# Half of one step's 1x1 convolution kept for the tail of a fused attention and wavelet kernel, and one gate applied a step later

## What was changed

`convolve` of step 16 is cut in two: its first 4 products stay where they were, its last 4 are kept. They and the 8 products of step 18 make a list of 12 fillers, which TensorE takes in the tail one or a few at a time: one before the turning of the last pixels, two and one around `turn_maps`, two before `spread_sig`, four behind it, two behind the MLP. Before there were 8 in four pairs: behind `turn_last`, before and behind `spread_sig`, and behind the MLP. The split parts of step 18 get buffers of their own (`o_hi_last`, `o_lo_last`), so that those of step 16 live on. Gate 2 is applied by DVE in step 18, behind its folds, where it was applied in step 17; ACT's sums for it come in step 19, and its high and low halves later still. ACT's evictions are interleaved to match, and the loads of y on the queue are reordered: the second one now waits for all attention products.

```diff
@@ -55,7 +55,7 @@
 GATE_AT = {8: 0, 12: 1, 16: 2, S - 1: 3}
 GATE_PIECE_AT = {10: 0, 14: 1, 17: 2}
-HALVES_AT = {12: 0, 16: 1, S - 2: 2}
+HALVES_AT = {12: 0, 16: 1}
 BLOCK = 32
@@ -78,6 +78,7 @@
 GROUP_AT = 14
 THIRD_SPREAD_AT = (2, 4)
 RESULTS = 3
+LATE_FIRST = 4
 Y_SLOTS = 6
 QUARTERS = (2, 3, 0, 1)
 LOWEST = -3.0e38
...
@@ -129,6 +130,8 @@
         unused = sb("unused", [P, 1])
+        with ExitStack() as area:
+            o_hi_last = sb("o_hi_last", [P, CT, POS], F32R, area)
         load_ring = [sb(f"load_ring{k}", [P, TILES, C + 2]) for k in range(2)]
         with ExitStack() as area:
@@ -197,7 +200,10 @@
             sig_all = sb("sig_all", [P, GPX], F32, area)
             o_lo_even = sb("o_lo0", [P, CT, POS], F32R, area)
             o_lo = [o_lo_even, sb("o_lo1", [P, CT, POS], F32R, area)]
-            out2 = [sb(f"out2_{k}", [P, CT, POS], F32, area) for k in (1, 0)][::-1]
+            out2_odd = sb("out2_1", [P, CT, POS], F32, area)
+            with ExitStack() as same:
+                o_lo_last = sb("o_lo_last", [P, CT, POS], F32R, same)
+            out2 = [sb("out2_0", [P, CT, POS], F32, area), out2_odd]
             key_hi = sb("key_hi", [P, TILES, C], F32R, area)
             key_lo = sb("key_lo", [P, TILES, C], F32R, area)
@@ -357,7 +363,7 @@
         def y_slot(u):
             k = u % Y_SLOTS
-            return slot(k) if k < 2 else more_y[k - 2][:]
+            return slot((1, 0)[k // (Y_SLOTS - 1)]) if k in (0, Y_SLOTS - 1) else more_y[k - 1][:]
         def y_rows(u):
             return y_slot(u).rearrange("p (t r) c -> p t r c", t=CT)
...
@@ -417,11 +423,27 @@
         LAST_OWN = S - 2
-        def conv_before(s):
-            return s + 4 * min((s + 1) // 2, OWN - 1)
-
-        def y_before(s):
-            return conv_before(s) + 1 if s < LAST_OWN else conv_before(S)
+        LATE_CONV = LAST_OWN - 2
+
+        def o_hi_of(s):
+            return o_hi_last if s == LAST_OWN else o_hi[s % 2]
+
+        def o_lo_of(s):
+            return o_lo_last if s == LAST_OWN else o_lo[s % 2]
+
+
+        FILLERS = [(LATE_CONV, i) for i in range(LATE_FIRST, 4 * CT)] + [(LAST_OWN, i) for i in range(4 * CT)]
+
+        def conv_before(s, m):
+            if s <= LATE_CONV:
+                return s + 4 * ((s + 1) // 2)
+            return s + 4 * (LATE_CONV // 2) + len(range(m, LATE_FIRST, 2))
+
+
+        def y_before(s, i):
+            if s < LATE_CONV or s == LATE_CONV and i < LATE_FIRST:
+                return conv_before(s, i % 2) + 1 + i // 2
+            return S + 2 * s + i // 2
         CONV_ALL = S + 4 * OWN
...
@@ -534,11 +556,11 @@
                     sp.wait_ge(split_ready[t], max(0, s - 1))
                 sp.dma_start(out2[s % 2][:].rearrange("p t n -> p (t n)"), x_pos[s]).then_inc(pos_loaded[s % 2], 16)
-            def store_y(s):
-                for t in range(CT):
-
-                    for n in range(2):
-                        sp.wait_ge(conv_used[n], y_before(s) + 2 + 2 * t)
+            def store_y(s, first=0, end=CT):
+                for t in range(first, end):
+
+                    for i in range(4 * t + 2, 4 * t + 4):
+                        sp.wait_ge(conv_used[i % 2], y_before(s, i) + 1)
                     sp.dma_start(y_dram[s // 2][:, t * POS:(t + 1) * POS], y_out[t][:]).then_inc(y_stored[t], 16)
@@ -564,8 +586,10 @@
                             load_keys(n + 3)
                         if n + 2 < S:
                             load_pos(n + 2)
-                    if s < LAST_OWN:
+                    if s < LATE_CONV:
                         store_y(s)
+                    elif s == LATE_CONV:
+                        store_y(s, 0, LATE_FIRST // 4)
             def load_y(u):
@@ -576,19 +600,23 @@
             sp.wait_ge(keys_ready, S * PIECES)
             load_y(0)
-            load_y(1)
             for t in range(CT):
                 sp.wait_ge(attn_done[t], S * JC)
+            load_y(1)
             sp.wait_ge(maps_loaded, 32 * GATES)
-            for u in range(2, 4):
-                load_y(u)
+            store_y(LATE_CONV, LATE_FIRST // 4)
+            load_y(2)
             for m in range(CT):
-                sp.wait_ge(conv_done[m], conv_before(S - 1) + 1)
-            for u in range(4, Y_SLOTS):
-                load_y(u)
-            store_y(LAST_OWN)
+                sp.wait_ge(conv_done[m], conv_before(S - 1, m) + 1)
+            load_y(3)
+            store_y(LAST_OWN, 0, 1)
+            load_y(4)
+            store_y(LAST_OWN, 1, 2)
+            for m in range(CT):
+                sp.wait_ge(conv_done[m], CONV_ALL)
+            load_y(Y_SLOTS - 1)
             for u in range(OWN):
                 for t in range(CT):
...
@@ -815,13 +843,13 @@
             def low_out(s):
                 dve.wait_ge(hi_ready, CT * s + 1)
-                dve.tensor_tensor(o_lo[s % 2][:, 0], out2[s % 2][:, 0], o_hi[s % 2][:, 0].bitcast(F32),
+                dve.tensor_tensor(o_lo_of(s)[:, 0], out2[s % 2][:, 0], o_hi_of(s)[:, 0].bitcast(F32),
                                   ALU.subtract).then_inc(split_ready[0], 1)
             def turn_channels(s):
                 for t in range(CT):
-                    dve.wait_ge(conv_used[t], conv_before(s) + 1)
+                    dve.wait_ge(conv_used[t], conv_before(s, t) + 1)
                 dve.wait_ge(chans_folded, 2 * s)
                 dve.transpose(turned_px, fused_of(s)).then_inc(px_turned, 1)
@@ -934,8 +962,10 @@
                 if s == S - 1:
                     sigmoid(SPREAD_GATE)
                     fold_groups(FOLDED - 1)
-                if s in GATE_PIECE_AT:
+                if s in GATE_PIECE_AT and s < S - 3:
                     gate(GATE_PIECE_AT[s])
+                if s == S - 2:
+                    gate(SPREAD_GATE - 1)
                 if s in HALVES_AT:
                     for u in own_of(HALVES_AT[s]):
                         low_half(u)
@@ -943,9 +973,10 @@
             for n in range(2):
                 map_rows(n)
             keep_turned_maps()
+            for u in own_of(SPREAD_GATE - 1):
+                low_half(u)
+            sigmoid(GATES - 1)
             low_half(LATE_OWN)
-            sigmoid(GATES - 1)
-            low_half(LATE_OWN + 1)
             gate_parts(GATES - 1)
             dve.wait_ge(gated, CT * MAXES)
...
@@ -1001,7 +1032,7 @@
                 last.then_inc(haar_done[t], 1)
-            for u in range(LATE_OWN + 2, OWN):
+            for u in range(LATE_OWN + 1, OWN):
                 low_half(u)
...
@@ -1189,14 +1220,17 @@
             def high_out(s):
-                act.wait_ge(conv_done[1], conv_before(max(0, s - 1)))
+                if s == LAST_OWN:
+                    act.wait_ge(keys_ready, (s + 1) * PIECES)
+                else:
+                    act.wait_ge(conv_done[1], conv_before(max(0, s - 1), 1))
                 for t in range(CT):
                     act.wait_ge(attn_used[t], (s + 1) * JC)
-                    act.activation(o_hi[s % 2][:, t], out2[s % 2][:, t], ACT.Copy).then_inc(hi_ready, 1)
+                    act.activation(o_hi_of(s)[:, t], out2[s % 2][:, t], ACT.Copy).then_inc(hi_ready, 1)
             def keep_fused(s, t):
-                act.wait_ge(conv_done[t], conv_before(s) + 1)
+                act.wait_ge(conv_done[t], conv_before(s, t) + 1)
                 if s == S - 1:
                     act.wait_ge(chans_folded, 2 * s)
@@ -1208,7 +1242,7 @@
                     t, n = i // 4, i % 4
                     act.wait_ge(y_stored[t], 16 * (s // 2))
-                    act.wait_ge(conv_done[n % 2], y_before(s) + 1 + 2 * t + n // 2)
+                    act.wait_ge(conv_done[n % 2], y_before(s, i) + 1)
                     act.activation(y_out[t][:, n * PX:(n + 1) * PX], conv_bank[n % 2][:, 0:PX], ACT.Identity,
                                    bias=vec[:, VEC["conv_b"] + t:VEC["conv_b"] + t + 1]).then_inc(conv_used[n % 2], 1)
...
@@ -1312,9 +1346,9 @@
                 if s + 2 < S:
                     high_keys(s + 2)
                 if s in GATE_AT and s + 2 >= S:
+                    for t in range(CT):
+                        add_up(SPREAD_GATE - 1, t)
                     map_exp(GATE_AT[s])
-                if s == S - 2:
-                    sum_and_split(GATE_PIECE_AT[s - 1])
                 if s + 1 < S:
                     high_out(s + 1)
                 if s in range(3, S - 2, 2):
@@ -1327,6 +1361,9 @@
                     keep_fused(s, 0)
                 if s >= S - 2:
                     store_maps(FOLDED - S + s)
+                if s == S - 1:
+                    for u in own_of(SPREAD_GATE - 1):
+                        high_half(u)
                 if s >= 0:
                     keep_fused(s, 1)
                 if s == 1:
@@ -1338,7 +1375,7 @@
                 if s == S - 1:
                     load_maps(GATES - 1)
                 if s >= 0 and own(s) and s < LAST_OWN:
-                    keep_y(s)
+                    keep_y(s, 0, LATE_FIRST if s == LATE_CONV else 4 * CT)
```

(65 more changed lines are left out.)

## What the kernel has to compute

```python
def _L0_conv_ref(x, conv_w, conv_b, gamma):
    v = x.reshape(B, C, N)
    key_sm = softmax(v, axis=1)
    q_sm = softmax(v, axis=2)
    vq = einsum('bcn,bdn->bcd', v, q_sm)
    out = einsum('bcn,bcd->bnd', key_sm, vq).reshape(B, C, H, W)
    out = gamma * out + x
    return einsum('bchw,oc->bohw', out, conv_w) + conv_b[None, :, None, None]

def _L1_conv_ref(x, ...):
    identity = x
    ll, lh, hl, hh = haar_dwt(x)
    fused = relu(bn_eval(conv1x1(concat([ll, lh, hl, hh]), fusion_w, fusion_b), ...))
    sp_map = conv7x7(concat([mean over channels, max over channels]), sa_w)
    spatial_out = sigmoid(sp_map) * fused
    avg_ch, max_ch = mean and max of spatial_out over all pixels
    ch_map = sigmoid(mlp(avg_ch) + mlp(max_ch))
    projected = relu(bn_eval(conv1x1(ch_map * spatial_out, proj_w, proj_b), ...))
    return haar_idwt(four quarters of projected) + identity

x = _L0_conv_ref(x, ...)          # x is (4, 256, 160, 160) float32
return _L1_conv_ref(x, ...)
```

## Where the time went without the edit

| | before |
|---|---|
| median of 3 runs | 724.55 us (724.11 to 725.0) |
| the profiled execution | 726.19 us |
| its slowest core's span (core 0) | 724.4 us |
| spans of all cores | 713.6 to 724.4 us |
| mean granted TensorE clock of all cores | 0.97 (core 0) to 0.992 (core 2) |
| PE busy | 661.5 us (91%) |
| DVE / ACT / POOL busy | 570.7 / 385.2 / 431.3 us |
| chain that ended last | PE 75%, DVE 18% |

### Its profile

One profiled execution on the slowest core, in us unless ns is written; L12 is line 12 of the kernel. 1 busy time (PEld: TensorE's weight loads), 2 busy tenths in 40 slices (PEclk: granted clock), 3 DMA queues, 4 the chain that ended last, 5 costly groups with the idle time before them and its releaser, 6 DMA issues.

```text
span 724.4 us, 11487 instructions; the slowest of 8 cores (713.6 to 724.4 us)
## 1 busy us (share of the span) xinstructions
PE 661.5 (91%) x4409; PEld 627.6 (87%) x4409; DVE 570.7 (79%) x857; ACT 385.2 (53%) x521; POOL 431.3 (60%) x170
## 2 busy tenths in 40 slices
PE   0788979979888899999999999999999999899995
PEld 0577868868767799999999999999999988799995
DVE  6899999999997576667675756867786867679997
ACT  2334444344343556565565646575566644466664
POOL 1879889889898645636363626354635551007886
PEclk9999999999999899999999999999999999869998
DMA  7853444243332446555546464745574243275985
GB/s 222 268 165 92 139 146 129 90 145 91 128 131 87 146 146 211 185 187 161 203 149 216 147 218 146 254 148 193 171 227 175 110 113 108 80 286 176 308 332 202
DMA packets 70965, 123.71 MB, mean 171 GB/s; under 512 B 3632, under 2 KB 61632, under 8 KB 67584
## 3 DMA queue, kind: packets, MB, share of 16 engines
q1 hardware_dynamic: 69360, 120.86, 50.5%
q10 hardware_dynamic: 1552, 2.13, 1.4%
HBM read 96.70 MB, written 26.28 MB: 170 GB/s over the span
## 4 chain that ended last, share of the span: by engine, by line
PE 75%; DVE 18%; POOL 3%; DMA 2%; issue 1%; ACT 1%; SPq 0%; ACTq 0%; DVEq 0%; POOLq 0%
PE psum L1546 59%; DVE tile_max L677 9%; PE psum L1454 6%; PE psum L1459 4%; DVE chan_max L688 2%; PE psum L1485 2%; POOL expo L1062 1%; DVE vqT L722 1%; PE psum L1439 1%; DMA sig_all<-sig_scratch 1%; DMA early_rows<-in_x_rows 1%; PE psum L1648 1%; PE psum L1626 1%; DVE chunk_max L684 1%; DVE first_max L669 1%
## 5 line engine op out<-in xcount | busy, mean ns | idle before, releaser
L1076 POOL TENSOR_TENSOR key_lo<-load_ring,key_hi 128x1024 fp32r<-128x1024 f32 (+1 forms) x57 | 108.1, 1916 | 156.8 <-ACT key_hi L1187 156.8
L1546 PE MATMUL psum<-vq_hi,key_hi 128*128 128x258 f32 x380 | 110.1, 290 | 5.0 <-DVE out L811 3.5
L1546 PE MATMUL psum<-vq_lo,key_hi 128*128 128x258 f32 x380 | 108.4, 285 | 0.0
L1546 PE MATMUL psum<-vq_hi,key_lo 128*128 128x258 f32 x380 | 108.2, 285 | 0.0
L1546 PE MATMUL psum<-o_hi,g_hi 128*128 128x320 f32 x320 | 99.5, 311 | 0.0
L1546 PE MATMUL psum<-o_lo,g_hi 128*128 128x320 f32 x320 | 99.2, 310 | 0.0
L1546 PE MATMUL psum<-o_hi,g_lo 128*128 128x320 f32 x320 | 99.2, 310 | 0.0
L751 DVE TENSOR_TENSOR load_ring<-load_ring,psum 128x1024 f32<-128x1024 f32 (+1 forms) x60 | 62.2, 1039 | 43.1 <-PE psum L1485 42.8
L1082 POOL TENSOR_TENSOR o_lo<-out,o_hi 128x1280 fp32r<-128x1280 f32 x20 | 71.7, 3587 | 34.5 <-ACT o_hi L1195 34.5
L811 DVE SCALAR_TENSOR_TENSOR out<-psum,attn_inv,out 128x256 f32<-128x256 f32 x200 | 87.6, 480 | 3.5
L1546 PEld LDWEIGHTS psum<-vq_hi,key_hi 128*128 128x128 f32 x380 | 73.6, 194 | 5.5 <-issue 3.6
(11 more groups left out here) (213 smaller groups left out, 1840.0 us busy)
## 6 DMA issues: line engine op xcount, KB each, us to landing
out<-in_x_pos SPq DMA_DIRECT2D x20, 1280.0 KB, 7.4
load_ring<-in_x_keys SPq DMA_DIRECT2D x20, 1280.0 KB, 7.7
y_scratch<-y_out SPq DMA_DIRECT2D x20, 640.0 KB, 4.6
out<-result SPq DMA_DIRECT2D x19, 640.0 KB, 8.2
load_ring<-in_x_rows SPq DMA_DIRECT2D x8, 1280.0 KB, 7.6
late_rows<-in_x_rows SPq DMA_DIRECT2D x4, 1280.0 KB, 8.2
last_rows<-in_x_rows SPq DMA_DIRECT2D x4, 1280.0 KB, 7.5
load_ring<-y_scratch SPq DMA_DIRECT2D x4, 1280.0 KB, 12.6
```

Source lines behind the costliest of these rows:

```text
L1076: pool.tensor_tensor(piece_of(by_place(key_lo_of(s)), n), piece_of(slot4(s % 2), n), piece_of(by_place(key_hi_of(s)), n).bitcast(F32), ALU ...
L1546: last = pe.matmul(dst, a, x, start=(i == 0 and a is a_hi and x is x_hi), stop=(i == len(pairs_) - 1 and a is a_lo))
```

## A guess before measuring

TensorE was taken to bound the kernel except in step 17 (DVE's gate 2) and the slow-clocked tail. Terms 3.5 + 1.7 + 2.1 + 4.5 = 11.8 us, less 1.3 us, gave 714.0 us, within 709.5 to 719.0.

## Measured

The kernel needs nearly the same time, 0.32% less.

The changed kernel takes 722.28 us (median of 6 executions, 721.54 to 723.15), the kernel before beside it 724.35 us (724.01 to 725.8): a ratio of 0.9968, 95% interval 0.9955 to 0.9981. It is faster by 2.1 us; the forecast was 10.5 us faster, and a time within 709.5 to 719.0 us.

The account below looks back on a forecast made before the run.

Parts of the forecast that it names:

- less 1.3 us: Deduction from the sum of 11.8 us, for fillers that wait for evictions.
- The gate in step 18: Steps 17 to 18: gate 2 goes where DVE has slack, so TensorE's idle 3.46 us and 1.7 us of slow clock go.
- The half convolution out of step 16: 24 matmuls, 3.6 us, leave step 16; DVE holds attention step 18 back by 1.5 us; step 19 ends 2.1 us earlier.
- forecast 7.3 us: The first three terms together: gate 2's idle time, the slow clock, and the half convolution out of step 16.
- The tail at full clock: Tail: moved matmuls fill TensorE's waits; at full clock 1.65 us of spreading, 1.71 and 1.2 us of pairs go: 4.5 us.
- the gate's two terms: Moving gate 2 to step 18: 3.5 us of TensorE's idle time and 1.7 us of slow clock go.
- The strongest way to a loss that the forecast named: Clock falls in step 18, tail stays at 1.2 GHz, y's stores hold ACT: 725.5 us; slower by over 0.2% given 0.04.

## Review

### Why the forecast was wrong: the last stage may not start before the last store has landed

The forecast was 714.0 us, from four terms: 3.5 us in which TensorE idles while DVE waits for gate 2's data and applies it, 1.7 us from the slow TensorE clock behind that, 2.1 us from the half convolution taken out of step 16, and 4.5 us from a tail at full clock, less 1.3 us. The kernel took 722.28 us, against 724.35 us before.

**The gate in step 18 (forecast 3.5 us and 1.7 us of clock): right in kind, too large in size.** TensorE's 3.46 us of waiting for DVE ahead of attention step 19 are gone on the slowest core, and the granted clock is 1.00 from 560 to 640 us where it had been 0.93 and 0.73 from 595 to 605 us. With the gate alone put back in step 17 TensorE waited 2.5 us for DVE again and the best execution took 724.71 us, no less than the kernel before. Where four cores of a die were at a clock of 0.98 or more, the slowest of them then spanned 722.6 us in the median, and 719.8 us in the changed kernel's own six executions: 2.8 us for both terms together. In the kernel before the wait had differed by core, 3.5 us on core 0 but 1.0 us on cores 1, 4 and 7, so what the slowest core won the others had never lost; and with the later second load of y DVE waits 1.8 us and not 2.8 us for the gate's data on core 0, even where the gate stays in step 17.

**The half convolution out of step 16 (2.1 us): near in size.** The new waits in step 18 measured 1.22 and 0.43 us against a forecast 1.5 us, and the clock stayed at 1.00; but the profile puts only the 0.43 us down to DVE, and what TensorE waited for in the other 1.22 us is open. With the half put back in step 16, step 19 ended 1.8 and, on a second chip, 1.4 us later in the mean of the cores at 0.98 or more. In all, step 19 ended 7.0 us earlier on the slowest core (forecast 7.3 us), but 3.9 us earlier in the mean of the eight cores (618.6 and 614.7 us).

**The tail at full clock (4.5 us): right up to the projection, and void behind it.** The second spreading of the gate took 1.91 us and not 3.56. From the end of step 19 to the projection's first product the slowest core took 18.6 us and not 21.8, 3.2 us less, as forecast (4.5 less 1.3 us), and that product started 10.1 us earlier than before. A tail of 18 to 20 us at full clock was there too with the gate moved and the half convolution back in step 16, so the 24 more matmuls cost the tail nothing, but its clock did not need them. This step of the forecast failed in taking the projection's first product for the start of the last stage, and so in putting the wait behind it at nothing. The stage's first butterfly on DVE waits for all stores of y. The last store was issued at 635.15 us, 5.6 us behind a load of 1280 KB, and landed 9.81 us later; the butterfly waited 5.6 us on the slowest core and 3.1 to 6.5 us on all others, TensorE waited 4.1 us for DVE behind it, and its clock fell to 0.50 in the next 5 us.

**The main cause of the small gain is this wait, and the order of the DMA queue makes it.** With the two loads of y that stood ahead of the last store issued behind it, and nothing else changed, the store landed in 4.6 us and not 9.8, core 0's first butterfly started at 638.2 us and not 644.9 us, the wait was 0 to 1.3 us on all eight cores, and the best executions took 716.55 and 716.99 us, with spans of 711.6 to 714.4 us where the changed kernel had 715.0 to 720.0. On another chip the same pair showed waits of 2.0 to 5.6 us and of 0 to 0.3 us, and where the four cores of a die were at 0.98 or more, the slowest of them spanned 719.5 us and 714.1 us in the median. The times of 716.55 and 716.99 us lie within the forecast's range, so this wait alone took the time out of it. The best of them still lacks 2.6 us to 714.0 us; the gate's two terms, sized on the slowest core of an execution 1.8 us longer than the median, were some 2.4 us too large (2.8 us for 5.2), which by this estimate is most of it. No run took the wait itself out of the program. The kernel before had issued its loads 17 us ahead of its last store, which landed in 2.9 us. The Trainium skill, page "DMA: Bandwidth & Descriptors", section "Queues, rings and completion order", says that each DMA engine takes the descriptors of a ring in their order, though a later one may finish its write first; the trace agrees with the order, with 9.81 us for the store issued 5.6 us behind a load and 4.6 us for the one issued ahead of the loads.

**Which part of the change makes the order bad.** The half convolution does. Its products must be evicted ahead of step 18's, so the first store of step 18 comes later, and the load that stands behind it in the queue is issued 5.6 us ahead of the last store instead of 9.8 us. With the half convolution put back in step 16 and all else as changed, the best executions took 717.13 and 716.94 us (before beside them 723.69 and 724.47), the wait was 0 to 2.1 us, and the last store landed in 4.7 us on core 0. So the gate's move, with the changed order of the early loads, gives 6.6 to 7.5 us in the best executions, and the half convolution takes some 4 us of it away again: on one chip the slowest of four cores at a full clock spanned 714.95 us without it and 719.5 us with it, in the median. With the two loads issued behind the stores the half convolution in the tail is a gain, but a small one: 714.1 us against 714.95 us for the slowest of four cores on that chip, and 1.5 and 2.0 us in the medians of all cores at a full clock on two chips. The best times with it (716.55 us) and without it (716.94 us) differ by 0.4 us.

**What the profile of before had shown.** The forecast read only the slowest core, whose first butterfly waited for ACT. Six of the other seven cores already waited for the store, by 0.5 to 2.8 us. Waits of DVE in the kernel before, core 4 (us in total, times, longest):

```profile
DVE pairs L989 <- DMA y_scratch<-y_out: 1.9, 1, 1.9
```

Core 4's butterflies began at 639.89 us, 8.6 us ahead of core 0's, and were already held by this. The forecast moved the slowest core to where core 4 was, and should have met that wait there. The strongest way to a loss that the forecast named had stores of y holding ACT's evictions and a slow clock; it had stores of y, but not DVE's wait for the last of them.

### What to carry to other kernels

When work is moved so that a chain ends earlier, list every wait of the stage that follows, its DMA semaphores too, and look at them on the fastest core of the trace, which is already where the slowest one is meant to be. In a queue that issues in order, put a small store that compute waits for ahead of large loads that are needed later. Put off only as many loads as it takes, since with a third one put off DVE waited 11.3 us for stores of the output where it had waited 5.2 us, and the best time was 720.2 us and not 716.6, as far as two chips can be compared. Here one load put off had already brought the wait down to 1.5 us at most.

### What the runs showed of the hardware

- A 640 KB store took from issue to landing 2.9 us when issued 17 us behind the last load, 4.6 us with three loads issued in the 2 us behind it, and 9.81 us when issued 5.6 us behind a 1280 KB load which itself took 13.2 us.
- A load on ACT's queue took longer beside more loads of SyncE's: the gate's, 640 KB issued by ACT at 588.42 us, 0.7 us before SyncE began to issue two loads of y at 589.15 us, landed after 7.2 us, and DVE waited for it until 595.60 us. The Trainium skill, page "DMA: Bandwidth & Descriptors", section "Issuing engines are not separate DMA queues", says that DMAs of all issuing engines run on the same 16 DMA engines and interleave there; the trace agrees, as with one of the two loads issued later the gate's load landed after 6.2 us and not 7.2.
- 1.22 and 0.43 us of idle TensorE 2 us apart in step 18 left its granted clock at 1.00, where it read 0.73 and 0.50 in the 5 us behind an idle 3.46 us ahead of step 19 and behind the hole at 640 to 645 us. In the changed kernel the clock fell from 645 to 650 us on the five cores whose butterflies had waited 5.0 us or more for the store (0.50 to 0.74) and stayed at 1.00 on the three that had waited 3.1 to 4.1 us.
